# Attention block on eight cores: value products take the keys' bank, query products come last in the output's bank

## The chip, the cores and the metric

The kernel runs on all eight cores of one Trainium2 chip, each with the same program and its own sequence. The metric is device time in microseconds (us) of the slowest core. Three executions of the kernel before took 120.17, 120.29 and 120.17 us, median 120.17.

## The reference

For x of shape (8, 512, 128), in float32:

```python
x = x + 0.5 * ffn(layernorm(x), w_gate, w_up, w_down)      # silu(gate) * up, hidden 384, int weights / 127
x = x + attn(layernorm(x), ln_gamma, ln_beta, w_qkv, w_out, b_out)
x = x + 0.5 * ffn(layernorm(x), w_gate, w_up, w_down)
```

`attn` normalises once more, projects to queries, keys and values for 16 heads of 64, scores each head with a causal mask, takes the softmax, multiplies by the values, joins the heads and projects back with `w_out` and `b_out`.

## The kernel before

Each core computes one of the eight sequences: 512 rows, held as four tiles of 128. The engines run in parallel and each has its own order, written out by hand; semaphores join them. The two feed-forward parts lie before and after the attention. The change touches only the attention.

The attention works in pairs of heads: eight pairs, 0 to 7. All heads' projections start from the same normalised input in transposed form, split into a high and a low part (`xa_hi`, `xa_lo`), and every later projection is three matmuls of 512 columns (`split_product`, lines 581 to 583): hi by lo, lo by hi, hi by hi. The weights of queries and keys are split in the same way, in groups of two pairs. ScalarE makes the high part (line 304, `qk_weights_hi`), GpSimd the low part by a subtraction (line 241).

The scores of a pair are cut into three steps of query tiles: (0, 1), (3), (2). A step has its own two PSUM banks (`b_s`, three sets, banks 0 to 5), one bank for each head of the pair. In a step, TensorE makes the scores (line 688), VectorE adds the mask and finds the row maximum (line 492), ScalarE takes the exponential (line 336), VectorE the reciprocal of the row sum (line 498), GpSimd multiplies by it (line 268), and TensorE turns the probabilities, in the same two banks (`transpose_probs`, line 699). ScalarE copies the turned probabilities of one bank to SBUF (`pt`, line 343) and VectorE those of the other (line 503). Only when both are copied may the scores of the step three later be written there.

Two banks are left. `b_o` (bank 6) takes the product of probabilities and values of a pair (`pair_values`, line 739), and after ScalarE has copied that out (line 352), the output projection of the pair (`pair_outputs`, line 759), which VectorE adds to the residual (`add_output`, line 518). `b_x` (bank 7) takes the projections of keys and queries for the pair two later.

TensorE's main loop runs over rounds n = 0 to 6. Round n turns the probabilities of pair n, makes the scores of pair n + 1 and then:

```python
pair_values(n)
if n + 2 < PAIRS: keys(n + 2)
if n < LAST - 1: pair_outputs(n)
if n + 2 < PAIRS: queries(n + 2)
if n < VROUNDS: values(n)
```

The values of heads 0 to 7 are made before the loop. Those of heads 8 to 15 are made by the last call, `values(n)`, one row tile of 128 in each of the first four rounds (`VROUNDS` = 4). They stand in the output's bank `b_o`, so they wait for `add_output(n)`, and the next round's `pair_values` waits until they are copied. Keys and queries share `b_x`, so queries wait for `copy_keys` on VectorE, and the next keys for `copy_queries` on ScalarE.

In a round ScalarE's order is: three copies of turned probabilities, the exponentials with the copy of the output among them, `copy_queries`, and in rounds 0 and 2 also the high part of the next weights; then the next round's three copies. VectorE's is: three copies of turned probabilities, six masked reductions with reciprocals between them, `copy_keys`, the last reciprocal, `add_output`, and in the first four rounds `copy_values`; then the next round's three copies.

Of the kernel before, what the change touches and what calls it, by code (L numbers as in the profile page):

```python
# [6 lines left out]
ALU, ACT = mybir.AluOpType, mybir.ActivationFunctionType  # L7
# [18 lines left out]
SM_SCALE = DH ** -0.5  # L26
# [6 lines left out]
VROUNDS = 4  # L33
# [3 lines left out]
def build_program(nc):  # L37
# [10 lines left out]
    with ctx:  # L48
        def sb(name, shape, dt=FP32):
            return ctx.enter_context(nc.sbuf_tensor(name, shape, dt))  # L50

        def sem(name):
            return ctx.enter_context(nc.semaphore(name))
# [13 lines left out]
        wv_hi = sb("wv_hi", [P, SEQ], FP32R)  # L67
        wv_lo = sb("wv_lo", [P, SEQ], FP32R)
# [6 lines left out]
        xa_hi = sb("xa_hi", [P, SEQ], FP32R)  # L75
        xa_lo = sb("xa_lo", [P, SEQ], FP32R)
# [13 lines left out]
        q_sb = [sb(f"q{i}", [P, SEQ]) for i in range(2)]  # L90
        k_sb = [sb(f"k{i}", [P, SEQ]) for i in range(2)]
        v_sb = sb("v", [P, HEADS // VGROUP, QT, SEQ])
# [15 lines left out]
        b_o, b_x = bank[6], bank[7]  # L108
# [15 lines left out]
        def tiles_of(s):  # L124
            return STEP_TILES[s // 3][s % 3]
# [35 lines left out]
        queries_done, keys_done, values_done = sem("queries_done"), sem("keys_done"), sem("values_done")  # L161
        queries_copied, keys_copied, values_copied = sem("queries_copied"), sem("keys_copied"), sem("values_copied")
        scores_done, maxima_ready, exps_ready, recips_ready, probs_ready = sem("scores_done"), sem("maxima_ready"), sem("exps_ready"), sem("recips_ready"), sem("probs_ready")
        probsT_done, pt_ready = sem("probsT_done"), [sem("pt_ready0"), sem("pt_ready1")]
        pv_done, o_ready, out_done, out_added = sem("pv_done"), sem("o_ready"), sem("out_done"), sem("out_added")
        stored = sem("stored")

        def chunk(t, c):
            return t[:, c * CT:(c + 1) * CT]
# [5 lines left out]
        def norm_chunk(i):  # L175
            return (0, 1, 0, 1, 1, 0)[i]

        def group_cols(i):
            return slice(GROUPS[i][0] * 2 * P, GROUPS[i][1] * 2 * P)

        def unit_cols(n, i):
            return slice((2 * n + i) * P, (2 * n + i + 1) * P)
# [7 lines left out]
        def _(sp):  # L190
# [7 lines left out]
            def load_qk(i):  # L198
                sp.dma_start(wqk[:, group_cols(i)], wqk_d[:, group_cols(i)]).then_inc(qk_loaded[i], 16)
# [23 lines left out]
        def _(pool):  # L223
# [11 lines left out]
            def qk_weights_lo(i):  # L235
                if i == 0:
                    pool.wait_ge(first_wqk_hi_ready, 1)
                else:
                    pool.wait_ge(wqk_hi_ready, i)
                cols = group_cols(i)  # L240
                pool.tensor_tensor(wqk_lo[:, cols], wqk[:, cols], wqk_hi[:, cols].bitcast(FP32), ALU.subtract).then_inc(wqk_lo_ready, 1)
# [11 lines left out]
                               base=0, pattern=[[-1, P]], channel_multiplier=1).then_inc(mask_ready, 1)  # L253
            pool.wait_ge(qk_loaded[0], 16)
            pool.tensor_copy(wqk_hi[:, group_cols(0)], wqk[:, group_cols(0)]).then_inc(first_wqk_hi_ready, 1)
            qk_weights_lo(0)
            for c in range(CHUNKS):
# [27 lines left out]
        def _(act):  # L285
# [59 lines left out]

            def copy_queries(n):
                act.wait_ge(queries_done, n - 1)
                act.activation(q_sb[n % 2][:, :], b_x[:, :], ACT.Copy, scale=SM_SCALE).then_inc(queries_copied, 1)

            def copy_output(n):  # L350
                act.wait_ge(pv_done, n + 1)
# [62 lines left out]
        def _(dve):  # L414
# [94 lines left out]

            def copy_values(kt):  # L510
                dve.wait_ge(values_done, kt + 1)
                dve.tensor_copy(v_sb[:, 1, kt, :], b_o[:, :]).then_inc(values_copied, 1)

            def add_output(n):
                if n == 0:
# [63 lines left out]
        def _(pe):  # L579
            def split_product(dst, lhs, rhs, start=True, stop=True):  # L580
                pe.matmul(dst, lhs[0], rhs[1], start=start, stop=False)  # L581
                pe.matmul(dst, lhs[1], rhs[0], start=False, stop=False)  # L582
                return pe.matmul(dst, lhs[0], rhs[0], start=False, stop=stop)  # L583
# [108 lines left out]
            def transpose_probs(s):  # L692
                blocks = cols_of(s) // P
                for h in range(2):
                    pe.wait_ge(probs_ready, 2 * s + h + 1)
                    for b in range(blocks):
                        for part in range(2):
                            rows, at = half(part), (h * blocks + b) * DH
                            last = pe.transpose(b_s[s % SLOTS][part][:, at:at + DH], prob[h][rows, s % SLOTS, b * P:(b + 1) * P],  # L699
                                                ident[rows, rows])  # L700
                last.then_inc(probsT_done, 1)

            def project(n, i, into):
                w = unit_cols(n, i)
                pe.wait_ge(wqk_lo_ready, n // 2 + 1)
                return split_product(into[:, :], (wqk_hi[:, w], wqk_lo[:, w]), (xa_hi[:, :], xa_lo[:, :]))

            def keys(n):
                if n == 2:
                    pe.wait_ge(early_v_ready[0], 3)  # L710
                else:
                    pe.wait_ge(queries_copied, n - 2)
                project(n, 1, b_x).then_inc(keys_done, 1)

            def queries(n):
                pe.wait_ge(keys_copied, n - 1)
                project(n, 0, b_x).then_inc(queries_done, 1)

            def values(kt):
                rows = slice(kt * P, (kt + 1) * P)  # L720
                pe.wait_ge(wv_lo_ready, 1)
                pe.wait_ge(out_added, kt + 1)
                split_product(b_o[:, :], (xa_hi[:, rows], xa_lo[:, rows]), (wv_hi[:, :], wv_lo[:, :])).then_inc(values_done, 1)

            def step_values(s, into, start, stop):

                n, tiles, blocks = s // 3, tiles_of(s), cols_of(s) // P
                g = n * 2 // VGROUP
                for ready in pt_ready:
                    pe.wait_ge(ready, s + 1)  # L730
                for kt in range(tiles[-1] + 1):
                    if tiles == (0, 1):
                        src, dst = ((0, 2), (2, 3))[kt], slice(kt * P, 2 * P)
                    else:
                        src, dst = (kt, kt + 1), slice(0, P)
                    for h in range(2):
                        head = (2 * n + h) % VGROUP
                        turned = pt[:, s % SLOTS, h * blocks + src[0]:h * blocks + src[1], :]
                        last = pe.matmul(into[half(h), dst], v_sb[:, g, kt, head * DH:(head + 1) * DH], turned.rearrange("p b q -> p (b q)"),  # L739
                                         start=start and kt == 0, stop=stop and kt == tiles[-1])  # L740
                return last

            def pair_values(n):
                if n == 0:
                    pe.wait_ge(early_v_ready[0], 3)
                    pe.wait_ge(early_v_ready[1], 1)
                elif n <= VROUNDS:
                    pe.wait_ge(values_copied, n)
                else:
                    pe.wait_ge(out_added, n)  # L750
                for i in range(3):
                    tiles = tiles_of(3 * n + i)
                    last = step_values(3 * n + i, b_o[:, tiles[0] * P:(tiles[-1] + 1) * P], i == 0, i == 2)
                last.then_inc(pv_done, 1)

            def outputs(n, c, into, start=False, stop=False):
                for t in range(TC):
                    q = c * TC + t
                    last = pe.matmul(into[:, t * P:(t + 1) * P], o_sb[n % 2][:, q * P:(q + 1) * P], wo[:, n, :],  # L759
                                     start=start and t == 0, stop=stop and t == TC - 1)  # L760
                return last

            def pair_outputs(n):
                if n == 0:
                    pe.wait_ge(o_loaded, 16)
                pe.wait_ge(o_ready, n + 1)
                outputs(n, 0, chunk(b_o, 0), start=True)
                outputs(n, 1, chunk(b_o, 1), stop=True).then_inc(out_done, 1)
# [28 lines left out]
            for n in range(LAST):  # L797
                for s in range(3 * n, 3 * n + 3):
                    transpose_probs(s)
                for s in range(3 * n + 3, 3 * n + 6):  # L800
                    scores(s)
                pair_values(n)
                if n + 2 < PAIRS:
                    keys(n + 2)
                if n < LAST - 1:
                    pair_outputs(n)
                if n + 2 < PAIRS:
                    queries(n + 2)
                if n < VROUNDS:
                    values(n)  # L810


            pe.wait_ge(bias_loaded, 16)
# [54 lines left out]
```

## Time and profile before

| | before |
|---|---|
| median of three executions | 120.17 us (120.17 to 120.29) |
| the profiled execution | 120.14 us |
| its span on the slowest core (core 7) | 118.3 us |
| spans of the eight cores | 117.5 to 118.3 us |
| granted TensorE clock, mean of each core | 0.999 to 1.000 |
| TensorE busy | 109.3 us, 92% |
| VectorE busy | 74.3 us, 63% |
| ScalarE busy | 71.4 us, 60% |
| GpSimd busy | 46.2 us, 39% |

The span runs from the first to the last instruction of a core; the time of the execution has some 1.8 us around it. Busy time is a share of the whole span and says nothing of who waits for whom at one place; the chain and the timeline do. Engines are called PE (TensorE's matmuls), PEld (its weight loads, which overlap matmuls), DVE (VectorE), ACT (ScalarE) and POOL (GpSimd). The ends of matmul rows are modelled, their starts are not.

### The profile page before, as it was taken

The page shows a single profiled execution, that of the slowest core. Times are in us where ns is not written, and L with a number is a line of the kernel's source. Part 1 is how long each engine was busy: PE and PEld are TensorE (multiplying, and loading weights), DVE is VectorE, ACT ScalarE, POOL GpSimd, SP SyncE. Part 2 cuts the span into 40 slices and gives each one's busy share as a digit, 9 for nine tenths or more (in the row PEclk, how much of TensorE's full clock was granted, in tenths as well). Part 3 has the DMA queues.
Part 4 walks back from the last instruction along what each step waited for, and adds up shares of the span by engine and source line. Part 5 has one row for each costly group of instructions (what it writes and reads, how often), then busy time and mean ns, then how long its engine had stood idle before and what let it go on. Part 6 is the DMA issues. An engine that isn't in the chain of part 4 may idle for free.

```text
span 118.3 us, 2714 instructions; the slowest of 8 cores (117.5 to 118.3 us)
## 1 busy us (share of the span) xinstructions
PE 109.3 (92%) x1016; PEld 78.8 (67%) x1016; DVE 74.3 (63%) x257; ACT 71.4 (60%) x206; POOL 46.2 (39%) x87
## 2 busy tenths in 40 slices
PE   5999994778989999999999999999999999899991
PEld 1378963444367686866868778688687789557890
DVE  0644266469279669659759957967967924452351
ACT  5114192288769686936965966696786783462330
POOL 3256022007950970760494192085084085012000
PEclk9999999999999999999999999999999999999999
DMA  3799800000000000000000000000000000000002
GB/s 98 172 238 212 321 0 0 0 3 6 0 3 0 0 6 0 3 6 0 0 6 0 0 0 6 3 0 0 6 3 0 6 0 0 0 6 0 0 0 89
DMA packets 2317, 3.52 MB, mean 30 GB/s; under 512 B 384, under 2 KB 1408, under 8 KB 2304
## 3 DMA queue, kind: packets, MB, share of 16 engines
q1 hardware_dynamic: 2304, 3.34, 10.3%
q8 instruction: 8, 0.13, 0.4%
q14 instruction: 5, 0.04, 0.1%
HBM read 3.08 MB, written 0.26 MB: 28 GB/s over the span
## 4 chain that ended last, share of the span: by engine, by line
PE 78%; DVE 9%; ACT 8%; POOL 2%; issue 1%; DVEq 0%; POOLq 0%
PE bank L739 14%; PE bank L688 14%; PE bank L699 9%; PE bank L759 6%; PE bank L615 5%; PE bank L592 5%; ACT prob L336 5%; PE bank L581 5%; PE bank L631 4%; PE bank L666 3%; PE bank L622 3%; PE bank L583 3%; PE bank L582 3%; DVE xn L444 2%; PE bank L587 2%; PE bank L600 2%
## 5 line engine op out<-in xcount | busy, mean ns | idle before, releaser
L268 POOL TENSOR_SCALAR prob<-prob,rrec 128x128 f32<-128x128 f32 (+2 forms) x64 | 32.7, 532 | 41.3 <-DVE rrec L498 41.3
L336 ACT ACTIVATE prob<-bank,negm 128x128 f32<-128x128 f32 (+2 forms) x64 | 32.9, 531 | 8.5 <-DVE negm L492 8.5
L492 DVE CUSTOM_DVE_ANT_0 bank<-bank,mask 128x128 f32<-128x128 f32 (+2 forms) x64 | 29.4, 523 | 2.3 <-PE bank L688 2.0
L688 PE MATMUL bank<-k,q 64*128 64x128 f32 (+3 forms) x128 | 19.7, 442 | 2.5 <-DVE k L485 2.1
L739 PEld LDWEIGHTS bank<-pt,v 128*64 128x64 f32 x288 | 16.2, 137 | 5.0 <-issue 3.6
L739 PE MATMUL bank<-pt,v 128*64 128x128 f32 (+1 forms) x288 | 19.4, 288 | 0.1
L688 PEld LDWEIGHTS bank<-k,q 64*128 64x128 f32 x128 | 11.1, 186 | 7.4 <-issue 5.5
L503 DVE COPY pt<-bank 128x384 f32<-128x384 f32 (+1 forms) x24 | 13.1, 596 | 4.7 <-PE bank L699 4.7
L343 ACT ACTIVATE pt<-bank 128x384 f32<-128x384 f32 (+1 forms) x24 | 11.6, 525 | 3.9 <-PE bank L699 3.7
L336 ACT ACTIVATION_READ_ACCUMULATOR prob<-bank,negm 128x1 f32 x64 | 13.4, 209 | 0.0
L699 PEld LDWEIGHTS bank<-ident,prob 64*128 64x128 f32 x320 | 10.7, 139 | 3.2 <-POOL prob L268 2.6
L699 PE MATMUL bank<-ident,prob 64*128 64x64 f32 x320 | 12.0, 226 | 0.0
L233 POOL TENSOR_TENSOR rstd<-vareps,minus_half 128x2 f32<-128x2 f32 x6 | 4.2, 696 | 17.0 <-DVE vareps L434 17.0
L299 ACT ACTIVATE h_f<-bank 128x256 f32<-128x256 f32 x12 | 4.5, 384 | 9.9 <-PE bank L622 9.7
L592 PE MATMUL bank<-zero_bf 128*128 128x512 bf16 x26 | 9.1, 491 | 1.3 <-POOL zero_bf L225 1.3
L759 PE MATMUL bank<-wo,o 128*128 128x128 f32 x64 | 9.5, 286 | 0.5 <-ACT o L356 0.5
L759 PEld LDWEIGHTS bank<-wo,o 128*128 128x128 f32 x64 | 8.0, 191 | 2.4 <-ACT o L352 1.2
L453 DVE SCALAR_TENSOR_TENSOR h_f<-h_f,bank 128x256 f32<-128x256 f32 x12 | 4.9, 419 | 7.2 <-ACT h_f L299 7.1
L492 DVE DVE_READ_ACCUMULATOR2_ANT negm<- 128x1 f32 x64 | 9.2, 144 | 0.0
L498 DVE RECIPROCAL rrec<-rsum 128x2 f32<-128x2 f32 (+1 forms) x24 | 4.1, 169 | 4.9 <-ACT prob L336 4.1
L631 PE MATMUL bank<-wffn,h_f 128*128 128x128 f32 x48 | 6.9, 283 | 0.1
L581 PE MATMUL bank<-xa_lo,wqk_hi 128*128 128x512 f32 x14 | 6.9, 491 | 0.0
(71 smaller groups left out, 133.8 us busy)
## 6 DMA issues: line engine op xcount, KB each, us to landing
wqk<-w_qk SPq DMA_DIRECT2D x4, 256.0 KB, 7.2
wffn_i<-w_ffn SPq DMA_DIRECT2D x3, 192.0 KB, 4.3
wv<-w_v SPq DMA_DIRECT2D x2, 256.0 KB, 5.8
wo<-w_o SPq DMA_DIRECT2D x1, 512.0 KB, 7.6
xres<-x SPq DMA_DIRECT2D x2, 128.0 KB, 2.8
out<-xres SPq DMA_DIRECT2D x2, 128.0 KB, 1.8
bout<-b_out SPq DMA_DIRECT2D x1, 128.0 KB, 7.4
vec<-vectors SPq DMA_DIRECT2D x1, 1.0 KB, 4.2
```

Of the source, the lines that this page charges most:

```text
L268: last = pool.tensor_scalar(cols, cols, stat(rrec, s, i, h), 1.0, ALU.mult, ALU.mult)
L336: last = act.activation(prob[h][:, s % SLOTS, cols], b_s[s % SLOTS][h][:, cols], ACT.Exp, bias=stat(negm, s, i, h), scale=-1.0, accum_out= ...
L343: act.activation(pt[:, s % SLOTS, 0:blocks, 0:DH], b_s[s % SLOTS][0][:, 0:blocks * DH].rearrange("p (b q) -> p b q", q=DH), ACT.Copy).then ...
L492: last = dve.tensor_tensor_reduce(tile, tile, mask[:, SEQ - P * (q + 1):], scale=-1.0, scalar=-MASKED, op0=ALU.add, op1=ALU.min, accum_out ...
L503: dve.tensor_copy(pt[:, s % SLOTS, 0:blocks, DH:], b_s[s % SLOTS][1][:, 0:blocks * DH].rearrange("p (b q) -> p b q", q=DH)).then_inc(pt_re ...
L581: pe.matmul(dst, lhs[0], rhs[1], start=start, stop=False)
L592: pe.matmul(into[:, :], zero_bf[:, 0:P], zero_bf[:, :], start=True, stop=True)
L631: last = pe.matmul(b_down[f][c][:, t * P:(t + 1) * P], h_f[:, i, t * P:(t + 1) * P], ffn_w(2, j), start=f == 1 and (j, t) == (0, 0), stop= ...
L688: last = pe.matmul(b_s[s % SLOTS][h][:, block_cols(s, i)], q_sb[n % 2][half(h), q * P:(q + 1) * P], k_sb[n % 2][half(h), 0:(q + 1) * P], s ...
L699: last = pe.transpose(b_s[s % SLOTS][part][:, at:at + DH], prob[h][rows, s % SLOTS, b * P:(b + 1) * P], ident[rows, rows])
L739: last = pe.matmul(into[half(h), dst], v_sb[:, g, kt, head * DH:(head + 1) * DH], turned.rearrange("p b q -> p (b q)"), start=start and kt ...
L759: last = pe.matmul(into[:, t * P:(t + 1) * P], o_sb[n % 2][:, q * P:(q + 1) * P], wo[:, n, :], start=start and t == 0, stop=stop and t == ...
```

## The change

In the first four rounds the value product and the query product change places and banks. Values go to `b_x`, behind the keys, and wait for the copied keys. Queries go last, to `b_o`, and wait for `add_output`. The waits of those who use the banks next follow from that. ScalarE's and VectorE's orders stay as they are; they read the other bank. From round 4 on, where there is no value product, queries stay in `b_x`.

```diff
+        def b_queries(n):
+            return b_o if 2 <= n < VROUNDS + 2 else b_x
...
             def copy_queries(n):
                 act.wait_ge(queries_done, n - 1)
-                act.activation(q_sb[n % 2][:, :], b_x[:, :], ACT.Copy, scale=SM_SCALE).then_inc(queries_copied, 1)
+                act.activation(q_sb[n % 2][:, :], b_queries(n)[:, :], ACT.Copy, scale=SM_SCALE).then_inc(queries_copied, 1)
...
             def copy_values(kt):
                 dve.wait_ge(values_done, kt + 1)
-                dve.tensor_copy(v_sb[:, 1, kt, :], b_o[:, :]).then_inc(values_copied, 1)
+                dve.tensor_copy(v_sb[:, 1, kt, :], b_x[:, :]).then_inc(values_copied, 1)
...
             def keys(n):
                 if n == 2:
                     pe.wait_ge(early_v_ready[0], 3)
+                elif n <= VROUNDS + 2:
+                    pe.wait_ge(values_copied, n - 2)
                 else:
                     pe.wait_ge(queries_copied, n - 2)
                 project(n, 1, b_x).then_inc(keys_done, 1)
 
             def queries(n):
-                pe.wait_ge(keys_copied, n - 1)
-                project(n, 0, b_x).then_inc(queries_done, 1)
+                if n < VROUNDS + 2:
+                    pe.wait_ge(out_added, n - 1)
+                else:
+                    pe.wait_ge(keys_copied, n - 1)
+                project(n, 0, b_queries(n)).then_inc(queries_done, 1)
 
             def values(kt):
                 rows = slice(kt * P, (kt + 1) * P)
                 pe.wait_ge(wv_lo_ready, 1)
-                pe.wait_ge(out_added, kt + 1)
-                split_product(b_o[:, :], (xa_hi[:, rows], xa_lo[:, rows]), (wv_hi[:, :], wv_lo[:, :])).then_inc(values_done, 1)
+                pe.wait_ge(keys_copied, kt + 1)
+                split_product(b_x[:, :], (xa_hi[:, rows], xa_lo[:, rows]), (wv_hi[:, :], wv_lo[:, :])).then_inc(values_done, 1)
...
                 elif n <= VROUNDS:
-                    pe.wait_ge(values_copied, n)
+                    pe.wait_ge(queries_copied, n)
                 else:
                     pe.wait_ge(out_added, n)
+                if n == VROUNDS:
+                    pe.wait_ge(values_copied, VROUNDS)
...
                 if n < LAST - 1:
                     pair_outputs(n)
+                if n < VROUNDS:
+                    values(n)
                 if n + 2 < PAIRS:
                     queries(n + 2)
-                if n < VROUNDS:
-                    values(n)
```

## Rows read from the trace of the kernel before

**Rows 1.** Page, busy time of TensorE: us, share of the span, instructions.

```profile
PE 109.3 (92%) x1016; PEld 78.8 (67%) x1016; DVE 74.3 (63%) x257; ACT 71.4 (60%) x206; POOL 46.2 (39%) x87
```

**Rows 2.** Chain of waits, in order of time: start us, us, what.

```profile
43.89 2.37 PE bank L688 x16
...
51.23 0.09 issue
```

**Rows 3.** Timeline, releaser and released: start us, us, engine, line, operation, tiles.

```profile
40.72 0.69 DVE L518 TENSOR_TENSOR xres<-bank,xres 128x512 f32<-128x512 f32 x1
41.53 0.19 PEld L581 LDWEIGHTS bank<-wv_lo,xa_hi 128*128 128x128 f32 x1 [0.63 <-issue]
...
49.52 0.69 DVE L508 COPY k<-bank 128x512 f32<-128x512 f32 x1 [0.69 <-PE bank L583]
50.27 0.19 PEld L581 LDWEIGHTS bank<-xa_lo,wqk_hi 128*128 128x128 f32 x1
50.49 0.69 DVE L518 TENSOR_TENSOR xres<-bank,xres 128x512 f32<-128x512 f32 x1
51.30 0.19 PEld L581 LDWEIGHTS bank<-wv_lo,xa_hi 128*128 128x128 f32 x1 [0.50 <-issue]
```

**Rows 4.** Timeline of ScalarE at the ends of rounds 0, 2 and 4.

```profile
41.37 0.60 ACT L348 ACTIVATE q<-bank 128x512 f32<-128x512 f32 x1 [0.91 <-PE bank L583]
41.86 0.62 ACT L304 ACTIVATE wqk_hi<-wqk 128x512 fp32r<-128x512 f32 x1
43.06 0.49 ACT L343 ACTIVATE pt<-bank 128x384 f32<-128x384 f32 x1 [0.57 <-PE bank L699]
...
61.53 0.62 ACT L304 ACTIVATE wqk_hi<-wqk 128x512 fp32r<-128x512 f32 x1
...
80.56 0.60 ACT L348 ACTIVATE q<-bank 128x512 f32<-128x512 f32 x1 [0.90 <-PE bank L583]
81.08 0.49 ACT L343 ACTIVATE pt<-bank 128x384 f32<-128x384 f32 x1
```

**Rows 5.** Timeline of round 0's start, ScalarE and TensorE.

```profile
32.67 0.62 ACT L378 ACTIVATE wv_hi<-wv 128x512 fp32r<-128x512 f32 x1
33.19 0.48 ACT L343 ACTIVATE pt<-bank 128x384 f32<-128x384 f32 x1
33.90 0.98 PEld L688 LDWEIGHTS bank<-k,q 64*128 64x128 f32 x12 [0.50 <-issue]
33.93 2.43 PE L688 MATMUL bank<-k,q 64*128 64x128 f32 x16 [0.39 <-DVE pt L503]
```

**Rows 6.** Timeline of TensorE after rounds 0, 1 and 4: transposes, then scores.

```profile
42.42 1.47 PE L699 MATMUL bank<-ident,prob 64*128 64x64 f32 x40
43.83 2.43 PE L688 MATMUL bank<-k,q 64*128 64x128 f32 x16
...
52.20 1.47 PE L699 MATMUL bank<-ident,prob 64*128 64x64 f32 x40
53.60 2.43 PE L688 MATMUL bank<-k,q 64*128 64x128 f32 x16
...
80.45 1.48 PE L699 MATMUL bank<-ident,prob 64*128 64x64 f32 x40
81.83 2.43 PE L688 MATMUL bank<-k,q 64*128 64x128 f32 x16
```

**Rows 7.** Timeline of VectorE, first copy of turned probabilities after rounds 0 and 4.

```profile
43.14 0.55 DVE L503 COPY pt<-bank 128x384 f32<-128x384 f32 x1
...
81.08 0.56 DVE L503 COPY pt<-bank 128x384 f32<-128x384 f32 x1 [0.61 <-PE bank L699]
```

**Rows 8.** Timeline of GpSimd around the start of round 1.

```profile
42.57 1.28 POOL L241 TENSOR_TENSOR wqk_lo<-wqk,wqk_hi 128x512 fp32r<-128x512 f32 x1 [0.28 <-ACT wqk_hi L304]
48.11 4.08 POOL L268 TENSOR_SCALAR prob<-prob,rrec 128x128 f32<-128x128 f32 x8 [4.26 <-DVE rrec L498]
```

## The prediction

> **What bounds the kernel now.** I read the page first. TensorE is busy for most of the span [rows 1], so the question for a reordering is whether TensorE ever waits in the rounds, and for whom. The chain of waits answers the first half: from the value product of round 0 on it runs on TensorE through every round, with small breaks marked "issue" of about 0.1 us, one in front of each value product [rows 2]. The timeline then gives the second half, because a TensorE row's start can be set against the end of what released it.
>
> Two places in a round matter here. One is the last product of a round, which is now the value product. It waits for VectorE's addition of the output bank. The addition ends at 40.72 + 0.69 = 41.41 in round 0 and the product's weight load starts at 41.53; in round 1 it is 50.49 + 0.69 = 51.18 and 51.30. The distance is 0.12 both times. The query product waits for the copy of the keys, and there the distance is 49.52 + 0.69 = 50.21 to 50.27, only 0.06 [rows 3].
>
> The other is the first score step after the round's end. It waits for ScalarE's and VectorE's copies of the first turned probabilities, since it overwrites the banks that they read. It starts 42.42 to 43.83 = 1.41 after the transposes in the round after round 0, 52.20 to 53.60 = 1.40 in the next, and 80.45 to 81.83 = 1.38 after round 4, which has no value product and in which queries already come last [rows 6]. VectorE's first copy ends at 43.14 + 0.55 = 43.69 and ScalarE's at 43.06 + 0.49 = 43.55 [rows 4, 7]: in value rounds VectorE's is the later one, 0.14 ahead of the scores.
>
> **The change part by part.** No matmul, copy, addition or transfer is added or taken away, and SyncE's queue is not touched. What changes is which bank, which wait and which place.
>
> 1. *The value product moves one place forward.* It waits for the copied keys (ready at 50.21) and stands behind the output product, where the query product stood at 50.27. If its wait takes the longer distance of 0.12, it starts 0.06 later than the query product did. That costs nothing: the product behind it starts only at about 51.24, and three matmuls from 50.33 on, at the pace that brings the value product from 41.53 to the transposes at 42.42 (0.89), are through at 51.22. The cover is 0.02 thin at worst; without it the cost would be a few hundredths a round.
>
> 2. *The query product moves to the last place and waits for the addition.* Output products and addition stand where they stood, so the addition ends at the same time. The query product is the form that followed its releaser at 0.06, the value product the form that followed at 0.12 [rows 3]. Which distance the moved product takes is not shown by any row; bounds are 0.12 (nothing gained) and 0.06. I take 0.06, as the query product has the same two waits in the same order as before, with another semaphore in the first. So each of four rounds ends 0.06 earlier. What is queued behind it on TensorE are the transposes of the next round; their probabilities are long there but for the last step, which is not needed for a further microsecond.
>
> 3. *VectorE's value copy comes earlier*, about 0.9 before the end of the round in place of just behind it. VectorE is then free when the first transposes are done, as it is after round 4. There its copy starts at 81.08 and ends at 81.64, and the scores start 1.38 after the transposes and not 1.41 [rows 6, 7]. Gain 0.03 where nothing else is late.
>
> 4. *ScalarE's query copy comes later*, and this is the price. It now starts with the transposes, 80.45 to 80.56 = 0.11 behind their start as after round 4 [rows 4, 6], and in ScalarE's order the copies of turned probabilities follow it. After rounds 1 and 3 it alone stands there. It takes 0.49 until the next may start (41.37 to 41.86), and 80.56 + 0.49 = 81.05 is just ahead of 81.08, when ScalarE's copy begins together with VectorE's: hidden, with 0.03 to spare. After rounds 0 and 2 the conversion of the next query and key weights stands between (line 304, the second one at 61.53). Before, both ran in ScalarE's free time while TensorE did the value product, and 0.57 was still left over [rows 4].
>
> For round 0, worked out: transposes at 42.42 - 0.06 = 42.36; query copy at 42.47; conversion at 42.47 + 0.49 = 42.96; the next instruction of ScalarE 0.52 later, which is what such a conversion took from start to start, 32.67 to 33.19 [rows 5], so 43.48; the copy of 384 columns ends 0.48 later at 43.96. Then the scores. In round 0's own prelude the same pile-up is seen: ScalarE's copy behind such a conversion ends at 33.19 + 0.48 = 33.67, TensorE has been idle and the weight load comes at 33.90, the scores at 33.93 [rows 5]. The row names VectorE's copy as what ended the wait, which at 33.90 is its second one, but the code asks only for the first; so I read 0.26 from ScalarE's copy. That gives 43.96 + 0.26 = 44.22 against 43.83: **0.39 later**. Round 2 has the same instructions: 0.39 again.
>
> Is any of it given back inside the round? The score steps take 2.43 after the stall at 33.93 and 2.43 at 43.83 [rows 5, 6], so TensorE doesn't catch up in them. The masked reductions, the exponentials, the copied output, the output product and the addition all follow from these scores. The whole round moves.
>
> The low part of the weights on GpSimd moves with the conversion, from 42.57 to about 43.7, and takes 1.28. GpSimd's next work comes at 48.11 with 4.26 idle before it [rows 8]. Its reader, the key product of pair 4, is a round later. Cost nothing; without that idle time 1.1.
>
> The remaining waits (keys for copied values, the output product of heads for copied queries, and one extra wait in pair 4) are for things that lie several microseconds back. Nothing.
>
> [...]
>
> **Sum.** Rounds 0 and 2: 2 x 0.39 = +0.78 (the 0.06 of step 2 is in it). Rounds 1 and 3: 2 x (-0.06 - 0.03) = -0.18. Together **+0.60**. The profiled execution took 120.14, so 120.74; the median shown is 0.03 above it, so 120.77. I write 120.75.
>
> **Bounds.** The distance from ScalarE's copy to the scores: if it is only the 0.14 of VectorE's copy [rows 6, 7], each late round costs 0.27, and the sum is +0.36. If instructions on ScalarE don't overlap (0.60 and 0.62, their full rows), the query copy ends 0.11 and the conversion 0.10 later, each late round costs 0.60, and in rounds 1 and 3 the query copy's end at 81.16 lies 0.08 behind 81.08, which eats their gain of 0.09: together +1.2. If step 2 gains nothing, all four rounds lose 0.06: +0.84.
>
> **Rivals.**
>
> *A, faster: the conversion doesn't bind.* Were the scores held by something that is not behind the conversion, only the gains would be left: 4 x -0.09 = -0.36, 119.8. For it: the view of waits names ScalarE's copies nearly nowhere, and before the change 0.57 of ScalarE's time was free. Against it: that free time lies ahead of the transposes and the query copy can't use it any more. It decides if ScalarE's first copy ends before 43.6, that is, if query copy and conversion together take under 0.62 from 42.47 on.
>
> *B, no change to tell.* Only one of the two conversions falls late, or the stall costs half since the distance behind ScalarE's copy shrinks to nothing (0.39 - 0.26 = 0.13 each): 0.26 - 0.18 = +0.08, 120.25. For it: the row at 33.93 names VectorE's second copy; if that is really what TensorE waited for, 0.26 is no price of ScalarE's.
>
> *C, slower by more: the value product is not through when the query product could start.* The cover of step 1 is 0.02. If the value product, in a bank that VectorE has just read for the keys, starts 0.12 later than I put it, the query product, its copy and all behind them are later by about as much in each of the four rounds: 0.60 + 4 x 0.12 = +1.1, 121.2; with the missing overlaps on ScalarE (the upper bound) up to 121.7. For it: the cover is thin. Against it: the key copy ends at 50.21 before as after, and nothing else is in front of the value product. It decides once the value product's weight load comes later than 50.35.
>
> **Chances.** The forecast (a sum between +0.27 and +0.9) 0.72, A 0.09, B 0.10, C 0.09. The range reaches from 120.3 to 121.2. About 0.2% (0.24 us) is what a measurement of this kernel can tell from no change: faster 0.09, same 0.13, slower 0.78.
>
> **What would show it.** In the changed kernel, after rounds 0 and 2: ScalarE with no idle time between query copy, conversion and first copy of turned probabilities; TensorE with an idle time of 0.3 to 0.4 before the scores (line 688 of the kernel before), with ScalarE's copy as what ended it; transposes to scores 1.86 and not 1.41. After rounds 1 and 3: 1.38, no idle time. The break in front of the last product smaller by 0.06. Rounds 4 to 6 as before. The forecast is wrong if the scores after round 0 start within 1.5 of the transposes, or if rounds 1 and 3 grow.

## The result and the profile after

The changed kernel takes 120.86 us in the median of 22 executions, the kernel before 120.17. The ratio is 1.0052, 95% interval 1.0043 to 1.0062: slower by about 0.62 us, where 0.60 was forecast and 120.3 to 121.2 was the range. The ratio leaves out one disturbed execution of each kernel and is not a ratio of medians: the means of the others are 120.21 and 120.84, 0.62 apart, while the medians lie 0.69 apart.

The profiled execution took 120.87 us, its span on the slowest core (core 2) is 119.0. The page of the changed kernel, first the busy times:

```profile
span 119.0 us, 2713 instructions; the slowest of 8 cores (118.3 to 119.0 us)
PE 109.5 (92%) x1014; PEld 79.0 (66%) x1016; DVE 74.8 (63%) x257; ACT 70.7 (59%) x206; POOL 46.4 (39%) x87
```

Nothing in it explains 0.6 us: the work is the same. The difference is in where TensorE waits. The view of waits, TensorE's rows for the scores (from whom, us in total, times, longest), first in the kernel before and then in the changed one:

```profile
PE bank L688 <- DVE k L485: 2.1, 2, 1.5
...
PE bank L688 <- DVE pt L503: 0.4, 1, 0.4
```

```profile
PE bank L692 <- DVE k L489: 2.1, 2, 1.5
...
PE bank L692 <- DVE pt L507: 1.2, 3, 0.4
```

Before, the waits that end with a copy of turned probabilities were one of 0.4, in the prelude of round 0 [rows 5]. Now they are three of 0.4. Lines have moved: the scores are line 692 (688 before), the copies of turned probabilities 347 and 507 (343 and 503), the products 585 to 587 (581 to 583), the transposes 703 (699).

The timeline of the end of round 0 and the start of round 1 in the changed kernel shows what stands ahead of the new wait:

```profile
39.63 0.69 DVE L512 COPY k<-bank 128x512 f32<-128x512 f32 x1 [0.70 <-PE bank L587]
40.43 0.19 PEld L585 LDWEIGHTS bank<-wv_lo,xa_hi 128*128 128x128 f32 x1
40.72 0.69 DVE L522 TENSOR_TENSOR xres<-bank,xres 128x512 f32<-128x512 f32 x1
41.01 0.40 PE L587 MATMUL bank<-wv_hi,xa_hi 128*128 128x512 f32 x1
41.46 0.19 PEld L585 LDWEIGHTS bank<-xa_lo,wqk_hi 128*128 128x128 f32 x1 [0.50 <-DVE xres L522]
42.36 1.47 PE L703 MATMUL bank<-ident,prob 64*128 64x64 f32 x40
42.46 0.60 ACT L352 ACTIVATE q<-bank 128x512 f32<-128x512 f32 x1 [2.00 <-PE bank L587]
42.96 0.62 ACT L308 ACTIVATE wqk_hi<-wqk 128x512 fp32r<-128x512 f32 x1
42.99 0.56 DVE L507 COPY pt<-bank 128x384 f32<-128x384 f32 x1 [0.86 <-PE bank L703]
43.48 0.48 ACT L347 ACTIVATE pt<-bank 128x384 f32<-128x384 f32 x1
43.49 0.69 DVE L507 COPY pt<-bank 128x512 f32<-128x512 f32 x1
43.66 1.27 POOL L245 TENSOR_TENSOR wqk_lo<-wqk,wqk_hi 128x512 fp32r<-128x512 f32 x1 [1.37 <-ACT wqk_hi L308]
44.21 0.71 PE L692 MATMUL bank<-k,q 64*128 64x128 f32 x6 [0.39 <-DVE pt L507]
```

The addition ends at 40.72 + 0.69 = 41.41, as before, and the last product's weights load at 41.46: 0.05 behind it, where it was 0.12 [rows 3]. ScalarE had been free for 2.00 us when the queries came, where it had been free for 0.91 [rows 4]. From 42.46 on it has no gap: query copy, conversion, and at 43.48 the first copy of turned probabilities, which ends at 43.96. Before, that copy started at 43.06 [rows 4]. The scores start at 44.21, 1.85 behind the transposes in place of 1.41 [rows 6].

The next round ends without a conversion. The same view, start of round 2:

```profile
52.51 1.47 PE L703 MATMUL bank<-ident,prob 64*128 64x64 f32 x40
52.61 0.60 ACT L352 ACTIVATE q<-bank 128x512 f32<-128x512 f32 x1 [1.87 <-PE bank L587]
53.13 0.49 ACT L347 ACTIVATE pt<-bank 128x384 f32<-128x384 f32 x1
53.88 0.67 PE L692 MATMUL bank<-k,q 64*128 64x128 f32 x5
```

Here the scores come 53.88 - 52.51 = 1.37 behind the transposes, before it was 1.40 [rows 6], and TensorE has no idle time ahead of them. So the starts of the scores stand against those of before as follows: 44.21 to 43.83, +0.38; 53.88 to 53.60, +0.28, so 0.10 was won back (the two cores stand 0.01 apart at the transposes before round 0, so their starts can be compared); and after round 2 the stall comes again:

```profile
62.17 1.47 PE L703 MATMUL bank<-ident,prob 64*128 64x64 f32 x40
62.77 0.62 ACT L308 ACTIVATE wqk_hi<-wqk 128x512 fp32r<-128x512 f32 x1
64.03 0.93 PE L692 MATMUL bank<-k,q 64*128 64x128 f32 x8 [0.39 <-DVE pt L507]
```

64.03 - 62.17 = 1.86. In this core, the scores after round 3 came some 0.06 later than in the other rounds without a stall; in six of the eight cores they did not.

### The profile page after: what moved, and what is told of

It reads as the page before. It is cut to its first block, busy times and chain, and to the rows that moved or that the text cites. A ratio compares the mean times of both kernels' runs of the same rounds, so it can differ in the third digit from the quotient of the medians.

```text
span 119.0 us, 2713 instructions; the slowest of 8 cores (118.3 to 119.0 us)
## 1 busy us (share of the span) xinstructions
PE 109.5 (92%) x1014; PEld 79.0 (66%) x1016; DVE 74.8 (63%) x257; ACT 70.7 (59%) x206; POOL 46.4 (39%) x87
## 4 chain that ended last, share of the span: by engine, by line
PE 76%; DVE 11%; ACT 8%; POOL 2%; issue 1%; POOLq 0%; DVEq 0%
PE bank L748 14%; PE bank L692 14%; PE bank L703 7%; PE bank L770 5%; PE bank L596 5%; PE bank L585 5%; PE bank L619 5%; ACT prob L340 5%; PE bank L635 4%; PE bank L670 3%; PE bank L626 3%; DVE pt L507 3%; PE bank L587 3%; PE bank L586 3%; DVE xn L448 2%; PE bank L591 2%
## 5 line engine op out<-in xcount | busy, mean ns | idle before, releaser
L352 ACT ACTIVATE q<-bank 128x512 f32<-128x512 f32 x6 | 3.6, 598 | 9.5 <-PE bank L587 9.5
```

## The experiments

My theory was that the whole price is ScalarE's conversion of the next weights, which now stands between the late query copy and the first copy of turned probabilities in rounds 0 and 2. The rivals: TensorE waits for VectorE's second copy, at whose end (43.49 + 0.69 = 44.18) the weights for the scores load, as the trace's own bracket says; or each exchanged round pays a part, as with a value product that isn't through.

**The conversion ahead of the query copy, in the changed kernel**

```diff
+                if n in (0, 2):
+                    qk_weights_hi({0: 2, 2: 3}[n])
                 if n + 2 < PAIRS:
                     copy_queries(n + 2)
-                if n in (0, 2):
-                    qk_weights_hi({0: 2, 2: 3}[n])
```

> The changed kernel with one move on ScalarE: in rounds 0 and 2 the conversion of the next weights stands ahead of the query copy and not behind it. Theory (the conversion behind the late query copy is the price): the conversion goes back into the time in which ScalarE waits for queries, the stall before the scores vanishes after rounds 0 and 2, and only the small gains are left, 4 x 0.09 = 0.36 under the kernel before: 119.8 us, ratio 0.997, transposes to scores 1.38 in all four rounds. Rival 1 (TensorE waits for VectorE's second copy of turned probabilities, as the trace names it): VectorE's copies don't move, so the scores stay at 1.85 behind the transposes after rounds 0 and 2 and the time at 120.8. Rival 2 (the exchange of banks itself costs, as a late value product): also 120.8 or little less.

Measured: 119.89 us, ratio to the kernel before 0.997 (0.9959 to 0.9981). The timeline of this kernel, start of round 1:

```profile
40.35 0.64 ACT L308 ACTIVATE wqk_hi<-wqk 128x512 fp32r<-128x512 f32 x1
42.37 1.47 PE L703 MATMUL bank<-ident,prob 64*128 64x64 f32 x40
42.47 0.60 ACT L352 ACTIVATE q<-bank 128x512 f32<-128x512 f32 x1 [1.48 <-PE bank L587]
43.00 1.48 ACT L347 ACTIVATE pt<-bank 128x384 f32<-128x384 f32 x3
43.00 1.66 DVE L507 COPY pt<-bank 128x384 f32<-128x384 f32 x3 [0.87 <-PE bank L703]
43.74 2.11 PE L692 MATMUL bank<-k,q 64*128 64x128 f32 x14
```

The conversion has gone into ScalarE's free time, the stall is gone (43.74 - 42.37 = 1.37). VectorE's three copies start at 43.00 and take 1.66, so they are just where they were in the changed kernel (42.99), and the scores now start while the second of them runs. So VectorE's second copy did not hold the scores in the changed kernel: the bracket names the wrong engine. One instruction moved one place, in two rounds, turns a loss of 0.5% into a gain of 0.3%.

**The same move in the kernel before**

The edit is the same diff, on the kernel before.

> The kernel before with the same move of the conversion ahead of the query copy. Theory: no change (within 0.1 us of 120.17), because ahead of the query copy and behind it ScalarE has free time in that kernel, 0.9 and 0.57 us. The query copy itself may slip by some hundredths, which nobody waits for. Rival (the conversion costs by being anywhere on ScalarE's way): it would be faster by several tenths here too, and then the place of the query copy is not what made the changed kernel slower.

Measured: 120.24 us, ratio 0.9999 (0.999 to 1.0009). No change: in these kernels the conversion costs only behind a query copy that is late.

**Only rounds 1 and 3 exchanged**, and **only rounds 0 and 2 exchanged**

```diff
+        SWAPPED = (1, 3)      # in the other kernel (0, 2)
...
+                if n in SWAPPED:
+                    values(n)
                 if n + 2 < PAIRS:
                     queries(n + 2)
-                if n < VROUNDS:
+                if n < VROUNDS and n not in SWAPPED:
                     values(n)
```

Banks and waits of each round follow from `SWAPPED` in the same way (a value tile in `b_x` waits for the keys, one in `b_o` for the addition; the next user of each bank waits for whoever used it last).

> Half of the change: only in rounds 1 and 3 do values take the keys' bank and queries come last in the output's bank; rounds 0 and 2 are as in the kernel before. Theory: these rounds have no conversion behind the query copy, so each gains 0.06 + 0.03: 0.18 under the kernel before, 119.99 us, ratio 0.9985. Rival 2 (each exchanged round pays a part of the 0.6): half of the loss, +0.3, 120.5 us.

Measured: 120.06 us, ratio 0.9987 (0.9976 to 0.9998).

> The other half: only in rounds 0 and 2. Theory: the whole price and none of the gains of rounds 1 and 3, 2 x 0.39 = +0.78, 120.95 us, ratio 1.0065, slower than the full change. Rival 2 (each exchanged round pays a part): +0.3, 120.5 us, faster than the full change.

Measured: 121.05 us, ratio 1.0067 (1.0055 to 1.0079).

Half of the change is faster than the kernel before, by 0.16, though its interval reaches from 0.02 to 0.29. The other half lies above the whole change, with intervals that still overlap a little. In us of 120.17 the halves are -0.16 and +0.81, in sum +0.65; the full change is +0.62. An equal part a round would have given +0.3 twice, which lies far outside both intervals. The traces show the same round by round, on the slowest core: from transposes to scores 1.41 after rounds 0 and 2 and 1.38 after 1 and 3 where 1 and 3 are exchanged, and 1.86 after rounds 0 and 2 and 1.41 after 1 and 3 in the other kernel. The price is in the two rounds with the conversion and the gain in the others.

**The suspected cost doubled, in the changed kernel**

```diff
+        spare = [sb(f"spare{i}", [P, SEQ], FP32R) for i in range(2)]
...
                 cols = group_cols(i)
+                if i > 1:
+                    act.activation(spare[i - 2][:, :], wqk[:, cols], ACT.Copy)
                 act.activation(wqk_hi[:, cols], wqk[:, cols], ACT.Copy).then_inc(wqk_hi_ready, 1)
```

> The changed kernel with the suspected cost doubled: in front of each of the two conversions behind a query copy (rounds 0 and 2) ScalarE makes the same conversion once more into a spare tile that nobody reads. Theory (the first copy of turned probabilities is late by what stands behind the query copy): each extra conversion takes 0.52 from start to start and lies bare, so +1.04 over the changed kernel, 121.8 to 121.9 us, ratio 1.014; transposes to scores 1.86 + 0.52 = 2.38 after rounds 0 and 2. Rival (part of it is still covered, or TensorE waits for VectorE's second copy): less than half of that, under 121.3 us.

Measured: 121.78 us, ratio 1.0129 (1.0112 to 1.0146). That is +1.55 on 120.17, 0.93 more than the full change, for two instructions that take 0.52 each from start to start. Its timeline at the start of round 1 (lines have moved by 3 more):

```profile
42.35 1.46 PE L706 MATMUL bank<-ident,prob 64*128 64x64 f32 x40
42.46 0.60 ACT L355 ACTIVATE q<-bank 128x512 f32<-128x512 f32 x1 [2.00 <-PE bank L590]
42.95 0.62 ACT L310 ACTIVATE spare<-wqk 128x512 fp32r<-128x512 f32 x1
43.47 0.62 ACT L311 ACTIVATE wqk_hi<-wqk 128x512 fp32r<-128x512 f32 x1
43.99 0.48 ACT L350 ACTIVATE pt<-bank 128x384 f32<-128x384 f32 x1
44.73 1.35 PE L695 MATMUL bank<-k,q 64*128 64x128 f32 x10 [0.92 <-DVE pt L510]
```

44.73 - 42.35 = 2.38 to the scores, 0.52 more than in the changed kernel, as expected: in the trace the added conversion is laid bare one for one. The time rose by 0.93, for 1.04 expected.

**The order of waits.** Two distances in the working were only read off: 0.06 against 0.12 behind the addition, and 0.25 behind ScalarE's copy. Both could be the place of a wait among others that an instruction has. In the kernel before, the value product's two waits were exchanged:

```diff
-                pe.wait_ge(wv_lo_ready, 1)
                 pe.wait_ge(out_added, kt + 1)
+                pe.wait_ge(wv_lo_ready, 1)
```

> The kernel before with the two waits of the value product written in the other order (the addition first, the low part of the weights second), nothing else. Theory: the 0.12 between the addition's end and the weight load, against 0.06 for the query product, is the place of the wait among two and not the product; so the load comes 0.06 behind the addition in four rounds: -0.24, 119.95 us, ratio 0.998. Rival: the distance belongs to the value product or its weights: no change.

Measured: 119.93 us, ratio 0.9979 (0.9971 to 0.9988), 0.25 in four rounds. The timeline at the end of its round 0:

```profile
40.83 0.69 DVE L518 TENSOR_TENSOR xres<-bank,xres 128x512 f32<-128x512 f32 x1
41.57 0.19 PEld L581 LDWEIGHTS bank<-wv_lo,xa_hi 128*128 128x128 f32 x1 [0.57 <-DVE xres L518]
```

40.83 + 0.69 = 41.52, and 0.05 to the weight load: the distance belongs to the place of the wait and not to the product.

In the changed kernel, a pair's first scores look at the copies of turned probabilities first in the program's order:

```diff
-                elif s % 3 == 0:
-                    pe.wait_ge(queries_copied, n - 1)
-                    pe.wait_ge(keys_copied, n - 1)
                 if s >= SLOTS:
                     for ready in pt_ready:
                         pe.wait_ge(ready, s - SLOTS + 1)
+                if s % 3 == 0 and s >= 6:
+                    pe.wait_ge(queries_copied, n - 1)
+                    pe.wait_ge(keys_copied, n - 1)
```

> The changed kernel with the waits of a pair's first score step in another order: first the two for the copies of turned probabilities (ScalarE's, then VectorE's), then those for copied queries and keys. Theory (TensorE waits for ScalarE's first copy, and 0.25 of the distance is four waits in a row behind the one that comes last): after rounds 0 and 2 the scores come about 0.07 behind the end of ScalarE's copy and not 0.25, 2 x 0.18 = 0.36 less; in the other rounds about 0.04 less, 4 x 0.04: together -0.5, 120.3 us. Rival 1 (TensorE waits for VectorE's second copy, as the trace names it): that copy doesn't move, so the stall after rounds 0 and 2 stays and the time is 120.8 but for a few hundredths.

Measured: 120.06 us, ratio 0.9995 (0.9986 to 1.0004): 0.0057 below the full change's ratio, about 0.68 us. Its timeline at the start of round 1:

```profile
42.34 1.46 PE L703 MATMUL bank<-ident,prob 64*128 64x64 f32 x40
42.97 1.66 DVE L507 COPY pt<-bank 128x384 f32<-128x384 f32 x3 [0.85 <-PE bank L703]
43.47 0.69 DVE L507 COPY pt<-bank 128x512 f32<-128x512 f32 x1
43.47 0.48 ACT L347 ACTIVATE pt<-bank 128x384 f32<-128x384 f32 x1
44.00 1.78 PE L692 MATMUL bank<-k,q 64*128 64x128 f32 x12 [0.19 <-ACT pt L347]
```

ScalarE's copy ends at 43.95 and the scores start 0.05 later, not 0.25. Now the bracket names ScalarE too. VectorE's copies stand where they stood, and the scores start at 44.00, ahead of the end of the second one (43.47 + 0.69 = 44.16). This settles that the wait was ScalarE's. But the gain is larger than the 0.5 that I expected: in the rounds without a stall I had put 0.04 and the scores came 0.07 to 0.08 earlier, and in the two with a stall 0.20 for 0.18.

**Both moves in the changed kernel**, and **tuned waits without the exchange**

The first kernel has the diffs of the first experiment and of the one just shown. The second is the kernel before with the value product's waits exchanged and the score waits first, VectorE's copy ahead of ScalarE's (`for ready in pt_ready[::-1]`).

> The changed kernel with the conversion ahead of the query copy and with the score waits in the new order. Theory: the conversion's move gives the 119.8 to 119.9 that it gave by itself, and each of the six rounds that have no late copy any more starts its scores about 0.04 earlier: -0.24, 119.6 us, ratio 0.9955. Rival: in these rounds the transposes themselves hold the scores, then 119.85.

Measured: 119.36 us, ratio 0.9931 (0.9918 to 0.9943).

> The kernel before, banks and places as they were, with the value product's waits in the other order and the score waits so that VectorE's copy, the later one there, is the last to be looked at. Theory: -0.06 in four rounds for the value product, -0.06 in the four rounds whose scores wait for VectorE's copy, -0.04 in two more: -0.56, 119.6 us. That would be all that the exchange of banks gives once its ScalarE price is gone, without the exchange. Rival: VectorE's copy behind the value copy is a price of its own that the order of waits doesn't remove: 119.9.

Measured: 119.29 us, ratio 0.9923 (0.9911 to 0.9936). Both are faster than expected, by 0.24 and 0.31. The first part of the reason was just seen: 0.04 more than expected in each of six rounds makes the 0.24. The second kernel also won 0.11 where I had put nothing, in the prelude of round 0, where the same two waits for copies now stand in the other order:

```profile
33.21 0.48 ACT L343 ACTIVATE pt<-bank 128x384 f32<-128x384 f32 x1
33.84 0.71 PE L688 MATMUL bank<-k,q 64*128 64x128 f32 x6 [0.29 <-ACT pt L343]
```

ScalarE's copy is the late one there. Its wait was written third, with 0.26 to the scores [rows 5], and is now written fourth, with 33.84 - 33.69 = 0.15. The timeline of the first, transposes and scores of round 2:

```profile
51.96 1.47 PE L703 MATMUL bank<-ident,prob 64*128 64x64 f32 x40
53.27 1.33 PE L692 MATMUL bank<-k,q 64*128 64x128 f32 x9
```

and of the second:

```profile
51.88 1.47 PE L699 MATMUL bank<-ident,prob 64*128 64x64 f32 x40
53.20 1.35 PE L688 MATMUL bank<-k,q 64*128 64x128 f32 x10
```

They take 1.31 and 1.32. Both kernels beat the kernel before and the changed one by more than a half per cent. Their intervals overlap. The pair is not matched in all but the exchange, as only the second has the 0.11 of the prelude; but from the transposes of one round to those of the next the slowest cores take 9.60 to 9.62 in the first kernel and 9.61 in the second, in each of rounds 1 to 3. So with the waits in a good order the exchange of banks, freed of its price, is worth nothing that these runs can tell.

## Why the prediction held, and where it was off

**The last product after the addition (step 2).** Expected 0.06 earlier in each round; the traces show 0.052 to 0.054 behind the addition for 0.114 to 0.116 before, in four rounds of eight cores, so 0.06. That the query product would keep its short distance was an assumption in the working. The exchange of two waits in the kernel before showed that it is the place of the wait: 0.25 in four rounds.

**The value product one place forward (step 1).** It starts 0.11 behind the key copy (39.63 + 0.69 = 40.32 to 40.43), as put. The cover was enough: in all four rounds of all eight cores the query product starts 0.05 to 0.06 behind the addition and so waits for it. How much is to spare is not shown. By the pace of the working, 0.89 from the value product's weight load on, it is 0.14 in round 0 (40.43 + 0.89 = 41.32, for 41.46). In round 1 the value product's weight load is at 50.71 and the query product's at 51.61, so it is 0.01 there, much like the 0.02 of the working. Rival C hung on that cover and did not come true: the value product loads 0.11 behind the end of the key copy, as put. Its upper figure was added up wrongly, too: 120.14 + 1.2 + 0.48 is 121.8 and not 121.7.

**VectorE's earlier value copy (step 3).** 1.37 to 1.38 between transposes and scores in rounds without a stall, as after round 4 before. The kernel with rounds 1 and 3 alone is 0.16 faster, for 0.18 expected; the interval is too wide to tell this step's 0.03 from nothing by the time alone.

**ScalarE's late query copy (step 4).** Query copy at 42.46 (42.47 in the working), conversion at 42.96, first copy of turned probabilities at 43.48 to 43.96, scores at 44.21 (44.22). The loss is +0.38 for 0.39. Moving away and doubling what stands in between moved the time by nearly what the rows said. The 0.26 between ScalarE's copy and the scores was taken against the bracket of the trace, which names VectorE's second copy in the changed kernel too. So one sign that the prediction named missed: ScalarE's copy was to be shown as what ended the wait, and it was only once the order of waits was changed. VectorE's second copy does end just then (43.49 + 0.69 = 44.18), but by chance; the kernels with the conversion first and with the score waits in the new order show that it is not what is waited for. Rival B rested on this bracket, or on only one of two conversions falling late; both fell late, with 1.85 and 1.86 to the scores.

**Given back inside the round.** Nothing was: the scores after round 0 are 0.38 late and those after round 1 are 0.28 late, which is the 0.10 of that round's own gain.

**GpSimd.** The subtraction moved from 42.57 to 43.66 and nobody waited for it, as put.

**Rival A** said that the conversion doesn't bind. It binds one for one, and the time that A would have given, 119.8, is what the kernel has once the conversion is out of the way: 119.89.

What I did not see is the larger thing: I took the 0.25 and the 0.12 as fixed prices of a wait and looked only at which of them the moved product gets. That they can be had back in every round without any exchange was in the same rows, and it is worth more (0.93 us by the ratio) than the exchange without its price (0.36).

## What to carry to other kernels

When a product is moved to the end of a round, look at the engine that copies it out and at what is queued behind that copy: here one conversion of 0.52 us, hidden for as long as the copy came early, cost 0.38 us twice, and putting it ahead of the copy turned the loss into a gain. Where an instruction has several waits, try the order in which they are written: here the wait that is met last belonged first, and that was worth 0.06 to 0.2 us a place. And test a releaser named by a trace against the count that the code waits for, before moving the engine that it names.

## What the runs showed of the hardware

In these kernels the distance from the end of a releaser to TensorE's next instruction went with the place of that wait among the waits that are written for the instruction. Starts and ends of all eight cores, to the nanosecond, give these distances in us:

| waits written | the one met last | releaser, to what | kernels | distance |
|---|---|---|---|---|
| two | first | addition, to weight load | changed; before with the value product's waits exchanged | 0.052 to 0.054 |
| two | first | key copy, to the query product's weight load | before | 0.052 to 0.054 |
| two | second | addition, to weight load | before | 0.114 to 0.116 |
| two | second | key copy, to the value product's weight load | changed | 0.114 to 0.117 |
| four | first | ScalarE's copy, to the scores | changed, score waits in the new order, after rounds 0 and 2 | 0.052 to 0.055 |
| four | first | VectorE's copy, to the scores | tuned waits, after rounds 0 to 3 | 0.054 to 0.056 |
| four | third | ScalarE's copy, to the scores | before, prelude of round 0; changed, after rounds 0 and 2, also with the conversion doubled | 0.254 to 0.256, once 0.345 |
| four | fourth | VectorE's copy, to the scores | before, after rounds 0 to 3 [rows 6, 7] | 0.145 to 0.147, once 0.163 |
| four | fourth | ScalarE's copy, to the scores | tuned waits, prelude of round 0 | 0.143 to 0.146 |

So in these runs it went with the place and not with the engine.

The trace shows what stands in that distance. In the changed kernel two records EVENT_SEMAPHORE stand on TensorE's queue between the end of ScalarE's copy (43.96) and the scores (44.21), at 43.995 and 44.105, of 0.051 each; the weight load comes at 44.18. By the semaphores in the trace's record the first of them is the wait written third, for ScalarE's copy, the second is the fourth and the second together, for VectorE's copy and the keys, and the wait written first, for the queries, stands on the weight load itself. The view of line 689 shows the two (line, operation, count, ns, first and last start in us):

```profile
L689 PEldq EVENT_SEMAPHORE  x2: 51/51/51, 44.0 to 44.1; - x2
```

In the kernel with the score waits in the new order no such record lies between the copy's end (43.95) and the weight load (44.00), and in the one with the value product's waits exchanged none lies between the addition's end (41.52) and the weight load (41.57), where the kernel before has one of 0.051 at 41.45, ahead of the load at 41.53. After the rounds in which TensorE showed no idle time, on the slowest cores, the scores started 1.38 behind the transposes in the kernel before after rounds 4 and 5, for 1.31 to 1.33 there with tuned waits, and 1.37 in the changed kernel after rounds 1, 4 and 5, for 1.30 with the new order of score waits. So the order of waits moved 0.05 to 0.07 there too. What the rest of the 1.30 is made of was not tried.
